# Holding back the PSUM eviction of a LayerNorm tile by one more tile in a fused attention and recurrent-FFN kernel

## The edit

The list `pends` now holds two evictions, so that the eviction of tile t-2 is emitted in tile t, between the small ScalarE operations of tile t and its transposes. The first tiles emit none, and two are emitted after the last tile. The wait of the transposes drops its "minus one", since the counter has then one eviction fewer in it: the transposes of tile t still ask for the eviction of tile t-2. The function `evac`, with its wait for `te_T` at the value that the counter has when `evac` is called, is as it was.

```diff
@@ emit_ln_tile_bf
     if pend is not None:
         pend()
     P.wait("gpsimd", "ve_rs")
...
     P.wait("tensor", "gp_lnapply")
-    P.wait("tensor", "ve_Tevac", max(P.v("ve_Tevac") - 1, 0))
+    P.wait("tensor", "ve_Tevac")
     po = 1024 * par2
     for ch in range(8):
         P.op("tensor", lambda t, ch=ch, po=po, lt=lt: t.transpose(
...
     def evac():
         P.wait("scalar", "te_T")
@@ emit_attention
-        pend = None
+        pends = []
         for tt in range(NKT):
-            pend = emit_ln_tile_bf(P, B, xg[b, 128 * tt:128 * (tt + 1), :],
-                                   tt, lnf, 128 * tt, slots, pend)
+            pd = pends.pop(0) if len(pends) >= 2 else None
+            pends.append(emit_ln_tile_bf(
+                P, B, xg[b, 128 * tt:128 * (tt + 1), :],
+                tt, lnf, 128 * tt, slots, pd))
...
-        if pend is not None:
-            pend()
+        for pd in pends:
+            pd()
```

More of the change, by code:

```diff
@@ L360, in emit_attention @@
         slots = cfg["ln_slots"]
-        pend = None
+        pends = []
         for tt in range(NKT):
-            pend = emit_ln_tile_bf(P, B, xg[b, 128 * tt:128 * (tt + 1), :],
-                                   tt, lnf, 128 * tt, slots, pend)
+            pd = pends.pop(0) if len(pends) >= 2 else None
+            pends.append(emit_ln_tile_bf(
+                P, B, xg[b, 128 * tt:128 * (tt + 1), :],
+                tt, lnf, 128 * tt, slots, pd))
         if not cfg["lnm_is_lnf"]:
             for tt in range(cfg["NQ"] // 128):
-                pend = emit_ln_tile_bf(P, B, xm[b, 128 * tt:128 * (tt + 1), :],
-                                       tt, lnm, 128 * tt, slots[0:2], pend)
-        if pend is not None:
-            pend()
+                pd = pends.pop(0) if len(pends) >= 2 else None
+                pends.append(emit_ln_tile_bf(
+                    P, B, xm[b, 128 * tt:128 * (tt + 1), :],
+                    tt, lnm, 128 * tt, slots[0:2], pd))
+        for pd in pends:
+            pd()
         P.wait("tensor", "ve_Tevac")
```

## The computation

```python
def attn(x, w_q, w_k, w_v, w_u, b_u):      # 16 heads of 64, causal
    q, k, v = x @ w_q, x @ w_k, x @ w_v
    att = softmax(mask(q k^T / 8))
    return (att @ v) @ w_u + b_u

def ffn(x, ...):                            # scan over the 16 batches' first axis
    ft = sigmoid(xt @ wf.T + c @ uf.T + bf)
    it = sigmoid(xt @ wi.T + c @ ui.T + bi)
    gt = tanh(xt @ wc.T + c @ uc.T + bc)
    c  = ft * c + it * gt
    return tanh(x @ wo.T + c_final @ uo.T + bo)

x = x + layernorm(attn(layernorm(x), ...))
x = x + layernorm(ffn(layernorm(x), ...))
```

## Where the time went without the edit

| what | value |
|---|---|
| time, median of 2 runs | 7111.36 us (7051.49 to 7171.24) |
| the profiled execution's own time | 6982.11 us |
| its span, slowest core (cores 6932.5 to 6980.3) | 6980.3 us |
| PE / DVE / ACT / POOL busy, share of the span | 68% / 32% / 21% / 6% |
| eight transposes of one tile (line 267), share of the chain that ended last | 4% |
| key projection (line 382), value projection (line 399), share of that chain | 13%, 13% |
| mean granted TensorE clock, 1030 to 1052 us (tiles of one batch) | 0.53 |
| mean granted TensorE clock, 1067 to 1180 us (projections of that batch) | 0.98 |
| idle time of ScalarE before line 277, waiting for line 267 | 345.4 us, 266 times |

### Its profile

The page is one execution under the profiler, slowest core; times in us unless marked ns, Lnnn a source line. Parts: engine busy times, 40 slices in busy tenths (PEclk is TensorE's granted clock), DMA queues, the critical chain, the costliest instruction groups (busy, mean ns, idle before and its releaser), DMA issues.

```text
span 6980.3 us, 84840 instructions; the slowest of 8 cores (6932.5 to 6980.3 us)
## 1 busy us (share of the span) xinstructions
PE 4735.9 (68%) x31972; PEld 2985.1 (43%) x31972; DVE 2207.0 (32%) x3874; ACT 1481.8 (21%) x2697; POOL 419.5 (6%) x367
## 2 busy tenths in 40 slices
PE   4877868687686876868778687876332139998222
PEld 2444444444444444444444444444111128887111
DVE  2232433324233232423324333242222333333333
ACT  1222131321314122141221313212000002222222
POOL 3010100101001010110101101010000100000000
PEclk8777868787787877868788687887555559999566
DMA  5010110101101010110101101010112220000222
GB/s 103 1 58 1 58 52 7 58 1 58 33 26 58 1 58 16 43 58 1 58 1 58 54 5 58 1 58 19 70 66 76 88 78 13 13 13 21 91 90 93
DMA packets 95066, 299.11 MB, mean 43 GB/s; under 512 B 14800, under 2 KB 14800, under 8 KB 94672
## 3 DMA queue, kind: packets, MB, share of 16 engines
q1 hardware_dynamic: 90000, 285.30, 12.4%
q0 software_dynamic: 4672, 8.39, 0.8%
HBM read 268.49 MB, written 33.55 MB: 43 GB/s over the span
## 4 chain that ended last, share of the span: by engine, by line
PE 58%; DVE 13%; ACT 10%; issue 8%; DMA 7%; POOL 3%; SPq 1%; DVEq 0%; ACTq 0%; POOLq 0%
PE PA L382 13%; PE PB L399 13%; PE PB L697 5%; PE PB L460 5%; PE PB L686 4%; PE PA L267 4%; ACT ex L496 4%; PE PB L425 3%; PE PA L476 3%; PE PA L593 2%; DVE of L528 1%; PE PB L767 1%; PE PA L540 1%; POOL lt L260 1%; POOL x_ L260 1%
## 5 line engine op out<-in xcount | busy, mean ns | idle before, releaser
L496 ACT ACTIVATE ex<-PA 128x1024 bf16<-128x1024 f32 (+15 forms) x1024 | 623.2, 623 | 2726.0 <-PE PA L486 2682.5
L382 PE MATMUL PA<-lnf,wk_sb 128*128 128x512 bf16 x4096 | 937.0, 394 | 21.8 <-ACT of L277 21.8
L399 PE MATMUL PB<-wv_sb,lnf 128*128 128x512 bf16 x4096 | 910.6, 386 | 0.0
L382 PEld LDWEIGHTS PA<-lnf,wk_sb 128*128 128x128 bf16 x4096 | 411.9, 101 | 545.1 <-issue 130.4
L460 PE MATMUL PB<-ex,va 128*65 128x256 bf16 (+15 forms) x4096 | 487.3, 244 | 206.2 <-ACT ex L496 135.5
L399 PEld LDWEIGHTS PB<-wv_sb,lnf 128*128 128x128 bf16 x4096 | 406.4, 99 | 501.6 <-issue 78.7
L389 DVE CAST kf<-PA 128x512 bf16<-128x512 f32 x512 | 354.3, 692 | 686.6 <-PE PA L382 686.6
L267 PE MATMUL PA<-identf,lt 128*128 128x128 f32 x1152 | 252.3, 392 | 455.5 <-POOL lt L260 363.2
L476 PE MATMUL PA<-qf,kf 128*128 128x256 bf16 (+15 forms) x4096 | 515.9, 256 | 22.1 <-DVE qf L436 22.1
L407 DVE CAST va<-PB 128x1024 bf16<-128x1024 f32 x256 | 314.1, 1227 | 602.4 <-PE PB L399 602.4
L521 DVE CAST rb<-PB 64x1024 bf16<-64x1024 f32 x64 | 77.9, 1217 | 1161.7 <-PE PB L514 1161.7
(11 more groups left out here) (99 smaller groups left out, 4949.7 us busy)
## 6 DMA issues: line engine op xcount, KB each, us to landing
xt<-xg SPq DMA_DIRECT2D x128, 512.0 KB, 4.4
xt<-xm SPq DMA_DIRECT2D x96, 512.0 KB, 4.6
ex<-xg SPq DMA_DIRECT2D x64, 512.0 KB, 4.6
of<-xg SPq DMA_DIRECT2D x64, 512.0 KB, 4.7
va<-alns SPq DMA_DIRECT2D x64, 256.0 KB, 4.7
va<-ln2s SPq DMA_DIRECT2D x32, 512.0 KB, 3.8
y<-lt SPq DMA_DIRECT2D x32, 512.0 KB, 3.0
alns<-ex SPq DMA_DIRECT2D x32, 256.0 KB, 2.0
```

Source lines behind the costliest of these rows:

```text
L382: P.op("tensor", lambda t, dmc=dmc, hp=hp, g4=g4, po=po: t.matmul(PA[:, po:po + 512], wk[:, 1024 * dmc + 128 * hp: 1024 * dmc + 128 * (hp ...
L399: P.op("tensor", lambda t, dmc=dmc, kt=kt, hf=hf, po=po: t.matmul(PB[:, po + 512 * hf: po + 512 * (hf + 1)], lnf[:, 2048 * dmc + 128 * kt: ...
L496: P.op("scalar", lambda s, vs=vs, slot=slot, idx=idx: s.activation(sub3(ex, 1024 * (idx % 2) + vs, [256, 4], [1, 256 - vs]), sub3(PA, slot ...
```

## On the chip

New time over old: 1.0159, so slower.

| | before | after |
|---|---|---|
| median of all runs | 7079.09 us (10 runs) | 7236.4 us (12 runs) |
| profiled execution, slowest core | 6980.3 us | 7068.4 us |
| core 7 of the profiled executions | 6936.6 us | 7063.2 us |

The kernel is slower: the ratio to the kernel before is 1.0159, with a 95% interval of 1.0113 to 1.0204, so a loss of just over 2% is not ruled out. The medians hold executions in which one die ran at a lower clock; the ratio leaves these out.

The account below looks back on a forecast made before the run. Alternating transposes and evictions were to bound the tiles: 7 us a batch, 113 us over 16 batches, or 80 us with 1.79 us transposes. It expected about 95 us (1.4%) more, 7195 us, range 7070 to 7300 us.

Parts of the forecast that it names:

- a loop of scaling, transposes, eviction and small operations: Tile stage before: four engines in a loop set the pace, 5.21 us for two tiles, 2.6 us each; the change opens it.
- The alternation takes 3.1 us a tile: Tile stage after: transposes and evictions take turns with nothing overlapped, 3.1 us a tile, 0.5 us more than before.
- two hand-overs of 0.09 and 0.06 us: Gaps within the 3.1 us tile: 0.09 us from transposes to the eviction, 0.06 us from eviction to the next transposes.
- The steps from tile 1 to tile 15: Tile stage of each batch: 14 steps of 0.5 us more, making 7 us for a batch.
- two evictions at the end: End of a batch's tiles: two evictions instead of one lie behind the last transposes, 1.0 us more.
- the earlier scaling of tile 15: End of a batch's tiles: it about gives back the 1.0 us of the second late eviction.
- Some transposes run at the full clock: Transposes in the tiles: 1.79 us a tile on average, so a 2.95 us period and 80 us in all instead of 113.
- A faster clock could turn it into a gain: TensorE at full clock in the tiles: transposes of about 1.1 us, period 2.3 us, about 7040 us; more idling speaks against it.
- The new place of the evictions on ScalarE: Rival in the own-tile-wait experiment: this place costs, so a tile still takes about 3.1 us, kernel about 7060 us; no chance given.

## Looking back

### Why the prediction was right

The prediction was a loss of about 95 us or 1.4%, within 2%. The ratio measured was 1.0159 (1.0113 to 1.0204), which is 111 us of 6980, and core 7 of the profiled executions grew from 6936.6 to 7063.2 us, 1.8%. Direction and mechanism held; the size was short. The absolute time tests little: 7195 us lies near the measured median of 7236.4 us, but the medians are 157 us apart and the ratio says 1.6%, so that nearness is luck. Two of the sums are also off: 14 x 0.5 us in 16 batches is 112 us and not 113, and 7195 us is 84 us above the 7111 us from which the prediction starts, not 95.

The main cause, shown by runs: the eviction of a tile is now emitted one tile later, and it waits for the transposes' counter at the value of that moment, which includes the next tile's transposes. Those in turn wait for the eviction before, so TensorE and ScalarE take turns, 1.94 us of transposes and 1.01 us of eviction with 0.24 us of handing over, 3.19 us a tile. With the eviction waiting for its own tile's count and nothing else changed, core 7 took 6867.3 us, 195.9 us less than after and 69.3 less than before. With only the "minus one" dropped from the transposes' wait in the kernel before, which makes the same alternation, the ratio was 1.0202 to it and the period 3.19 us again. With each eviction done twice, 1.10 us more, the period grew by 1.10 us.

Point by point:

- "What set the pace before was a loop of scaling, transposes, eviction and small operations that gave two tiles in 5.21 us." This bears out in the main: with the loop open and no alternation a tile took 2.20 us, where 15 tiles before took 37.97 us, 2.53 each. The change did open it; the gain was lost to the new wait. The loop was not the whole of it: in 7 of the 13 batches 3 to 15 loads hold 10 to 25% of the chain of the kernel before, from the first to the sixteenth scaling (core 7).
- "The alternation takes 3.1 us a tile", put together from durations at the low clock and two hand-overs of 0.09 and 0.06 us. Measured: 3.19. The way from the eviction to the transposes was 0.15 us and not 0.06 (the eviction ends at 1031.27, transposes start at 1031.42). The 0.06 us was read from one pair of lines of before, an eviction that ends at 1341.34 and transposes that start at 1341.40, and was no hand-over. These transposes started 0.26 us behind the end of their own scaling, as in these lines of before:

```profile
1339.95 1.19 POOL L260 TENSOR_SCALAR x_<-of,nm,rs 128x1024 f32<-128x1024 f32 x1 [1.91 <-ACT rs L254]
1340.32 1.01 ACT L277 CAST lnf<-PA 128x1024 bf16<-128x1024 f32 x1 [0.90 <-PE PA L267]
...
1341.40 1.94 PE L267 MATMUL PA<-identf,x_ 128*128 128x128 f32 x8 [1.17 <-ACT lnf L277]
```

  In 21 of 25 places on core 3 from 380 to 4700 us where the profile of before puts an eviction down as the releaser, the transposes start 0.25 or 0.26 us behind the scaling, while the eviction ended 0.01 to 0.18 us earlier. That the scaling set these starts is read from this pattern.
- "The steps from tile 1 to tile 15 cost 14 x 0.5 us a batch, two evictions at the end 1.0 us, and the earlier scaling of tile 15 gives 1.0 back." Measured on core 7 (means of batches 3 to 15): from the transposes of tile 1 to those of tile 15 the kernel before took 36.06 us and the kernel after 44.45, 8.39 more or 0.60 a step; the two query tiles gave back 1.56 (8.47 to 6.91), and from the last transposes to the key projection it was 0.93 more. The parts have the signs forecast. The 0.9 at the end is again the late count and not the holding back: with two evictions held but each waiting for its own tile, the way from the last scaling to the key projection took 4.75 us, as before (4.74).
- "Some transposes run at the full clock, 1.79 us a tile on average, so 80 us rather than 113." This is the term that was mis-sized. The average was taken from the kernel before, but the alternation leaves TensorE idle for 1.25 us in each 3.19, and the granted clock was lower: from the first to the sixteenth scaling of batches 3 to 15 it was 0.58 before and 0.51 after on average (core 7), and the transposes took 1.92 us a tile. With the low clock throughout the sum was 112, and the stages of core 7 make 124. The discount of some 20 us for transposes at the full clock was not there. With the average the forecast period was 2.95 us, 0.24 short of the 3.19 measured: 0.15 of it is the transposes, 0.09 the hand-over of the point above.
- "A faster clock could turn it into a gain, but TensorE idles more, which speaks against it." The clock did not rise: the mean granted clock in the tiles of a batch was 0.50 to 0.54 after, so nearly all of the time it was at its lower level, 1.2 GHz.
- The new place of the evictions on ScalarE, behind the small operations of two tiles later, was a rival cause. It cost nothing visible: it is the same in the variant that took 6867.3 us.

The granted clock in one stretch of tiles each, before, after, and with the eviction waiting for its own tile (core 7; the stretch and its length, busy us of PE, PEld, DVE, ACT and POOL with their instructions, then PEclk, the granted clock, the DMA share and GB/s):

```profile
965.00:995.00 30.00, 21.47 (x98) 17.30 (x97) 19.75 (x49) 16.93 (x36) 13.44 (x12) 0.58 0.65 210
```

```profile
1000.00:1030.00 30.00, 18.08 (x76) 14.76 (x77) 17.37 (x42) 13.64 (x30) 11.05 (x11) 0.51 0.53 162
```

```profile
962.00:984.00 22.00, 13.83 (x83) 11.14 (x81) 15.96 (x40) 13.19 (x31) 11.28 (x10) 0.84 0.75 244
```

The clock moves a good deal within a kernel. The third stretch is a high one: as means from the first to the sixteenth scaling of batches 3 to 15 on core 7 the granted clock was 0.74 with the eviction waiting for its own tile (0.69 to 0.80), 0.58 before (0.54 to 0.68) and 0.51 after (0.50 to 0.54). Two groups of the third stretch that follow each other:

```profile
970.04 1.94 PE L267 MATMUL PA<-identf,lt 128*128 128x128 f32 x8 [0.19 <-POOL lt L260]
971.92 1.07 PE L267 MATMUL PA<-identf,x_ 128*128 128x128 f32 x8
```

The Trainium skill, page "TensorE: Matmul & The Clock Gate", section "Part 1: The HAM clock gate", has it that the throttled clock is the default and that activity releases it. By that rule the variant that runs the most transposes in a given time should have the highest granted clock, and the traces agree: 0.74 at 2.20 us a tile, 0.58 at 2.53, 0.51 at 3.0 on average. Section "Part 4: PE-mode transpose" of the same page of the Trainium skill says that the full clock does not engage for transposes. These runs differ: in the stretch from 962 to 984 us TensorE ran nothing but transposes, at a mean granted clock of 0.84, and in the lines above a group of eight took 1.07 us right behind one that took 1.94. The measurement decides.

The page "Perfetto Trace Analysis" of the Trainium skill, section "Optimizing Tensor Performance", advises rotating matmul groups through PSUM banks so that the eviction of one overlaps the next group's matmuls. Both kernels rotate through two halves of PSUM; the trace after shows that this isn't enough, as a period of 3.19 us has 1.94 of transposes and 1.01 of eviction, one after the other with no overlap.

### What to carry to other kernels

When work is emitted later than before and waits for "the counter as it stands now", note the counter's value where the producer is emitted and wait for that; else each step of delay adds one more producer to the wait. With two buffers, a consumer that waits for one producer step too many makes producer and consumer take turns, although the buffers alternate as before. After such a change, look at what ended the idle time before the engine that should be fed: if it is now the consumer of its own output, the buffers aren't overlapping.

### What the runs showed that was not expected

The clock differed between the variants, in the direction that makes their differences larger. With the eviction waiting for its own tile, the transposes took 1.54 us a tile on core 7 (225.3 and 217.9 us busy for 288 tiles) at a mean granted clock of 0.74 in the tiles; before they took 1.80 us (254.1 and 264.0) at 0.58, and after 1.92 (275.8 and 278.5) at 0.51. That the clock follows from the denser transposes is argued from these three means, not tested by itself. How much of the 69.3 us that this variant gained on before comes from the clock and how much from the shorter waits was not separated.

Opening the loop moved the limit to loads: at 2.20 us a tile core 7 drew 202 GB/s on average from the first to the sixteenth scaling of batches 3 to 15, beside 170 before, and a load of 512 KB into a freed buffer took 4.8 to 5.4 us on the chain. Loads hold 28 to 55% of the chain in these tiles and transposes at most 14%.
